# Two-bank gates, one identity product per side, and the delta scan's VectorE and ScalarE programs written out for all 64 tiles

### What does this kernel compute?

```python
# gates: experts' logits from the normalised tokens (7, 8, 8 or 4 + 16 columns)
logits = xn @ gate_w + gate_b

# layer 1, feed-forward: gated delta rule for each of 4 experts, batch and head
def step(S, x):                       # S: [expert, batch, head, 64, 64]
    qt, kt, vt, bt, gt = x
    S = S * jnp.exp(gt)[..., None, None]
    kv = jnp.einsum('bhk,ebhkv->ebhv', kt, S)
    delta = (vt[None] - kv) * bt[..., None]
    S = S + kt[None, :, :, :, None] * delta[..., None, :]
    ot = jnp.einsum('bhk,ebhkv->ebhv', qt * scale, S)
    return (S, ot)
```

### What was edited?

The gates get two PSUM banks of each kind and three buffers for the transposed batch (and for the normalised one), with loops written out; where the transposed stream is kept, it is copied straight into its place. TensorE is two transposes ahead of the logits. In the scan the identity product of a level's swapped half covers both 64-column blocks at once and comes ahead of the products that add to it. VectorE and ScalarE no longer loop in the scan.

```diff
+def gate_pipeline_pe(core, pe, turn, logits):
+    turn(0)
+    turn(1)
+    for b in range(B):
+        logits(b)
+        if b + 2 < B:
+            turn(b + 2)
...
-        xTb = s.sb("xTb", [D, L])
-        pT, pG = s.ps("pT"), s.ps("pG")
+        if ff.xT is None:
+            ring = [s.sb(f"xTb{j}", [D, L]) for j in range(RING)]
+            turned = [ring[b % RING][:] for b in range(B)]
+        else:
+            turned = [ff.xT[:, b * L:(b + 1) * L] for b in range(B)]
+        pT, pG = [s.ps(f"pT{j}") for j in range(2)], [s.ps(f"pG{j}") for j in range(2)]
...
-                    pe.wait_ge(xT_ready, b)
+                    if b > 1:
+                        pe.wait_ge(xT_ready, b - 1)
...
-                turn(0)
-                with pe.Fori(0, B - 1) as b:
-                    turn(b + 1)
-                    logits(b)
-                logits(B - 1)
+                gate_pipeline_pe(core, pe, turn, logits)
...
-                with act.Fori(0, B) as b:
+                for b in range(B):
                     act.wait_ge(xT_there, b + 1)
-                    act.wait_ge(g_there, b)
-                    if ff.xT is not None:
-                        act.wait_ge(xT_kept, b)
-                    nc.scalar.activation(xTb[:], pT[:, 0:L], ACT.Copy).then_inc(xT_ready, 1)
-                    if ff.xT is not None:
-                        act.wait_ge(xT_ready, b + 1)
-                        nc.scalar.activation(ff.xT[:, bass.ds(b * L, L)], xTb[:], ACT.Copy).then_inc(xT_kept, 1)
+                    if b >= RING and ff.xT is None:
+                        act.wait_ge(g_there, b - RING + 1)
+                    nc.scalar.activation(turned[b], pT[b % 2][:, 0:L], ACT.Copy).then_inc(xT_ready, 1)
...
-                feed(0)
-                feed(1)
-                with dve.Fori(0, B - 2) as b:
-                    feed(b + 2)
-                    logits(b)
-                logits(B - 2)
-                logits(B - 1)
+                for b in range(RING):
+                    feed(b)
+                for b in range(B):
+                    logits(b)
+                    if b + RING < B:
+                        feed(b + RING)
...
```

The gates of layers 0 and 3 (`stage_slot_logits`) change in the same way. The scan:

```diff
-                        for j in range(2):
-                            if lv < NL - 1:
+                        if lv < NL - 1:
+                            for j in range(2):
                                 for r in range(2):
                                     nc.tensor.matmul(far[half(1 - r), 1, j, :], swap[half(r), A, j, :], swap[half(r), T, j, :],
                                                      start=True, stop=True)
+                        for r in range(2):
+                            nc.tensor.matmul(far[half(1 - r), 2, :, :], core.ident[half(r), half(r)], swap[half(r), X_],
+                                             start=True, stop=False)
+                        for j in range(2):
                             for r in range(2):
-                                nc.tensor.matmul(far[half(1 - r), 2, j, :], swap[half(r), A, j, :], swap[half(r), X_, j, :],
-                                                 start=True, stop=False)
-                            for r in range(2):
-                                mm = nc.tensor.matmul(far[half(1 - r), 2, j, :], core.ident[half(r), half(r)], swap[half(r), X_, j, :],
-                                                      start=False, stop=True)
+                                mm = nc.tensor.matmul(far[half(1 - r), 2, j, :], swap[half(r), A, j, :], swap[half(r), X_, j, :],
+                                                      start=False, stop=j == 1)
                         mm.then_inc(S["swap_there"], 1)
...
-                for c in range(2):
-                    tile(0, c)
-                with act.Fori(0, PAIRS - 1) as m:
-                    for c in range(2, NCH):
+                for m in range(PAIRS):
+                    for c in range(NCH):
                         tile(m, c)
-                    for c in range(2):
-                        tile(m + 1, c)
-                for c in range(2, NCH):
-                    tile(PAIRS - 1, c)
...
-                for c in range(NCH):
-                    tile(0, c, step)
-                for c in range(2):
-                    tile(1, c, step)
-                FIRST = step.n - PER_PAIR
-                with dve.Fori(1, PAIRS - 1) as m:
-                    loop = Chain(dve, S["chain"], m * PER_PAIR + FIRST)
...
-                for c in range(2, NCH):
-                    tile(PAIRS - 1, c, tail)
+                for m in range(PAIRS):
+                    for c in range(NCH):
+                        tile(m, c, step)
```

More of the change, by code:

```diff
@@ L410, in __init__ @@
         self.c = s.sb("c", [P, NT, 8])
+def gate_pipeline_pe(core, pe, turn, logits):
[5 more added lines that the diff above has]
+            turn(b + 2)
 def stage_gate_logits(core, ff, gate, gate_bias, E, src=None):
     nc = core.nc
+    RING = 3
     with ExitStack() as ctx:
@@ L419, in stage_gate_logits @@
         bias = s.sb("bias", [P, E])
-        xn = s.sb("xn", [P, TB, D])
-        xTb = s.sb("xTb", [D, L])
-        pT, pG = s.ps("pT"), s.ps("pG")
-        w_in, xn_ready, xT_there, xT_ready, xT_kept = (s.sem(n) for n in ("w_in", "xn", "xT_psum", "xT", "xT_kept"))
+        xn = [s.sb(f"xn{j}", [P, TB, D]) for j in range(RING)]
+        if ff.xT is None:
[4 more added lines that the diff above has]
+        pT, pG = [s.ps(f"pT{j}") for j in range(2)], [s.ps(f"pG{j}") for j in range(2)]
+        w_in, xn_ready, xT_there, xT_ready = (s.sem(n) for n in ("w_in", "xn", "xT_psum", "xT"))
         g_there, logit_ready = s.sem("g_there"), s.sem("logit")
@@ L438, in turn @@
                     pe.wait_ge(xn_ready, b * TB + TB)
-                    pe.wait_ge(xT_ready, b)
+                    if b > 1:
+                        pe.wait_ge(xT_ready, b - 1)
                     for t in range(TB):
-                        mm = nc.tensor.transpose(pT[:, t * P:(t + 1) * P], xn[:, t, :], core.ident[0:P, 0:P])
+                        mm = nc.tensor.transpose(pT[b % 2][:, t * P:(t + 1) * P], xn[b % RING][:, t, :], core.ident[0:P, 0:P])
                     mm.then_inc(xT_there, 1)
@@ L445, in logits @@
                     pe.wait_ge(xT_ready, b + 1)
-                    pe.wait_ge(logit_ready, b)
+                    if b > 1:
+                        pe.wait_ge(logit_ready, b - 1)
                     for t in range(TB):
-                        mm = nc.tensor.matmul(pG[0:P, t * E:(t + 1) * E], xTb[:, t * P:(t + 1) * P], w[:],
+                        mm = nc.tensor.matmul(pG[b % 2][0:P, t * E:(t + 1) * E], turned[b][:, t * P:(t + 1) * P], w[:],
                                               start=True, stop=True)
                     mm.then_inc(g_there, 1)
-                turn(0)
-                with pe.Fori(0, B - 1) as b:
-                    turn(b + 1)
-                    logits(b)
-                logits(B - 1)
+                gate_pipeline_pe(core, pe, turn, logits)
             @block.scalar
             def _(act):
-                with act.Fori(0, B) as b:
+                for b in range(B):
                     act.wait_ge(xT_there, b + 1)
-                    act.wait_ge(g_there, b)
-                    if ff.xT is not None:
-                        act.wait_ge(xT_kept, b)
-                    nc.scalar.activation(xTb[:], pT[:, 0:L], ACT.Copy).then_inc(xT_ready, 1)
-                    if ff.xT is not None:
-                        act.wait_ge(xT_ready, b + 1)
-                        nc.scalar.activation(ff.xT[:, bass.ds(b * L, L)], xTb[:], ACT.Copy).then_inc(xT_kept, 1)
+                    if b >= RING and ff.xT is None:
+                        act.wait_ge(g_there, b - RING + 1)
+                    nc.scalar.activation(turned[b], pT[b % 2][:, 0:L], ACT.Copy).then_inc(xT_ready, 1)
             @block.vector
@@ L474, in feed @@
                 def feed(b):
-                    dve.wait_ge(xT_there, b)
+                    if b >= RING:
+                        dve.wait_ge(xT_there, b - RING + 1)
                     for t in range(TB):
                         if src is None:
-                            normalise(core, xn[:, t, :], b * TB + t).then_inc(xn_ready, 1)
+                            normalise(core, xn[b % RING][:, t, :], b * TB + t).then_inc(xn_ready, 1)
                         else:
-                            nc.vector.tensor_scalar(xn[:, t, :], src[:, bass.ds(b * TB + t, 1), :].rearrange("p a c -> p (a c)"),
-                                                    1.0, None, ALU.mult).then_inc(xn_ready, 1)
+                            nc.vector.tensor_scalar(xn[b % RING][:, t, :], src[:, b * TB + t, :], 1.0, None, ALU.mult
+                                                    ).then_inc(xn_ready, 1)
                 def logits(b):
@@ L486, in logits @@
                     if gate_bias is None:
-                        last = nc.vector.tensor_scalar(out, bank_rows(pG, E), 1.0, None, ALU.mult)
```

(52 more changed lines are left out.)

### What did one profiled run look like?

How to read it: one execution, slowest core, us unless ns; L and a number is a source line. 1 busy time by engine, 2 the same in 40 slices (tenths; PEclk the granted TensorE clock), 3 DMA queues, 4 the chain that set the end, 5 groups by cost and what they waited for, 6 DMA issues and landing times. The chain is left out here.

```text
span 4772.8 us, 140946 instructions
## 1 busy us (share of the span) xinstructions
PE 3598.5 (75%) x59892; PEld 2709.1 (57%) x59892; DVE 2365.6 (50%) x5781; ACT 1723.2 (36%) x3144; POOL 1210.2 (25%) x1192
## 2 busy tenths in 40 slices
PE   6511569973999888889988956888499988879626
PEld 5401435552777777777777745666377755546425
DVE  5560242434666666666666644555411127746522
ACT  1100213432555455555555523333233323325212
POOL 0105300003545455454545410000000011011044
PEclk6555756976999999999999978999699988869659
DMA  1213230000010111101011041221100000000134
GB/s 56 60 55 77 55 141 1 2 1 18 25 32 23 41 35 38 41 25 38 25 41 48 15 115 49 77 77 47 37 0 0 0 5 1 1 5 2 27 76 146
DMA packets 134240, 185.84 MB, mean 39 GB/s; under 512 B 19129, under 2 KB 91908, under 8 KB 133572
## 3 DMA queue, kind: packets, MB, share of 16 engines
q1 hardware_dynamic: 109507, 130.34, 9.6%
q0 software_dynamic: 24192, 47.50, 3.2%
HBM read 103.53 MB, written 74.09 MB: 37 GB/s over the span
## 5 line engine op out<-in xcount | busy, mean ns | idle before, releaser
L2221 POOL MEMSET a_zeros<- 128x512 f32 x2 | 1.0, 524 | 1193.9 <-POOLq L180 1193.9
L2968 PE MATMUL d_pB<-d_lev 64*64 64x64 f32 x4096 | 293.3, 221 | 1.5 <-issue 1.3
L2971 PE MATMUL d_pB<-d_lev,ident 64*64 64x64 f32 x4096 | 289.5, 219 | 1.4 <-issue 1.4
L2948 PEld LDWEIGHTS d_pA<-d_lev 64*64 64x64 f32 x4096 | 171.3, 133 | 196.0 <-ACT d_lev L3142 166.9
L2948 PE MATMUL d_pA<-d_lev 64*64 64x64 f32 x4096 | 237.9, 232 | 52.2 <-POOL d_lev L3240 18.3
L634 ACT ACTIVATE f2e_hid<-f2e_pH,f2e_b 128x500 f32<-128x500 f32 x256 | 173.3, 677 | 269.5 <-PE f2e_pH L607 268.4
L3389 DVE TENSOR_TENSOR d_lev<-d_pA,d_lev 128x384 f32<-128x384 f32 x384 | 207.6, 553 | 122.3 <-PE d_pA L2956 122.3
L2956 PE MATMUL d_pA<-d_lev 64*64 64x128 f32 x3072 | 242.6, 273 | 3.4 <-issue 3.4
L597 PEld LDWEIGHTS f2e_pY<-f2e_w,f2e_hid 128*125 128x125 f32 x2048 | 231.7, 188 | 23.1 <-issue 22.1
L3142 ACT ACTIVATE d_lev<-d_pB 128x384 f32<-128x384 f32 x384 | 175.6, 486 | 187.6 <-PE d_pB L2971 187.0
L607 PE MATMUL f2e_pH<-f_xT,f2e_w 128*128 x512 | 227.0, 586 | 18.9 <-DMA f2e_w<-in_L_ffn_w 18.9
(11 more groups left out here) (661 smaller groups left out, 10329.0 us busy)
## 6 DMA issues: line engine op xcount, KB each, us to landing
k_planes<-zero SPq DMA_DIRECT2D x1, 15872.0 KB, 43.8
a_kT<-in_L_attn_k SPq DMA_DIRECT2D x16, 900.0 KB, 4.6
a_vT<-in_L_attn_v SPq DMA_DIRECT2D x16, 900.0 KB, 6.4
d_plane<-k_planes SPq DMA_DIRECT2D x16, 896.0 KB
k_kept<-d_plane SPq DMA_DIRECT2D x8, 896.0 KB
o_kept<-k_kept SPq DMA_DIRECT2D x16, 448.0 KB
tok_xT<-in_xT SPq DMA_DIRECT2D x16, 375.0 KB
f_rows<-f_outbox SPq DMA_DIRECT2D x12, 448.0 KB
```

The costliest lines, as they stand in the source:

```text
L2948: nc.tensor.matmul(near[half(r), 0, j, :], stay[half(r), T, j, :], stay[half(r), A, j, :], start=True, stop=True)
L2968: nc.tensor.matmul(far[half(1 - r), 2, j, :], swap[half(r), A, j, :], swap[half(r), X_, j, :], start=True, stop=False)
L2971: mm = nc.tensor.matmul(far[half(1 - r), 2, j, :], core.ident[half(r), half(r)], swap[half(r), X_, j, :], start=False, stop=True)
```

### How fast was the old version?

| | |
|---|---|
| profiled execution | 4774.54 us, span 4772.8 us, mean granted TensorE clock 0.85 |
| busy, whole span | PE 75%, PEld 57%, DVE 50%, ACT 36%, POOL 25% |
| gate of layer 0, copies out of PSUM start | 191.2 to 219.9 us |
| gate of the delta layer | 1048.6 to 1077.8 us |
| gate of layer 2 | 3382.1 to 3410.8 us |
| gate of layer 3 | 4516.5 to 4545.2 us |
| scan, result of tile 0 to result of tile 63 | 1199.94 to 2779.50 us |
| 1400 to 1600 us, in the scan | PE 181.14, DVE 131.47, ACT 106.57, POOL 105.92 us busy of 200; clock 0.97 |

### What happened to the run time?

Faster: a run takes 1.5% less time than it did.

The changed kernel took 4702.83, 4697.12, 4691.27 and 4702.40 us, a median of 4699.76 us; the kernel before, run beside it, had a median of 4774.53 us. The ratio is 0.9847 with an interval of 0.9802 to 0.9891. The profiled execution took 4702.83 us, its span is 4701.1 us.

What follows compares the result with a forecast made beforehand. TensorE was taken to bound both the new gates' batches (about 1.25 us) and the scan's undisturbed tiles (23.1 to 23.9 us). Gains of 30 + 20 + 5 = 55 us gave 4718 us, 4680 to 4758 in 8 cases of 10.

Steps and rivals of the forecast that it cites:

- the identity product: Scan: one product of 128 columns per side instead of two of 64 gains 0.1 us a tile, 5 us in all.
- three gates: All gates but the first feed-forward one: 0.7 us x 15 batches, some 10 us a gate, 30 us in all.
- VectorE's jumps: Scan: written out, VectorE loses its loop's jump back, about 4 us in each of five tiles, 20 us.
- TensorE's loads as what bounds a batch: Gates: 0.29 us for transposes and 0.96 for logits, about 1.25 us a batch instead of 1.95.
- the first gate gains nothing: First feed-forward gate: done at 221.4 us, but the next stage began at 228.15, behind clearing transfers; no gain.
- The strongest way to the other side: Scan: long programs' fetching stalls TensorE 4 us in one of three of 64 tiles, 85 us; 4800 us; no own chance.

Runs made afterwards that it cites:

- the second measurement: The changed kernel, unaltered, against the kernel before in more rounds: 4712.28 us (11 runs) against 4773.09 (16 runs), ratio 0.9926.

### Why the prediction held, and which of its steps did not

The forecast was 4718 us, 55 us less, with 30 from three gates, 20 from VectorE's jumps and 5 from the identity product. The first measurement gave 4699.8 against 4774.5 us and the second, with 11 and 16 runs, 4712.3 against 4773.1. Both times lie in the range of 4680 to 4758. But the change is worth less than the 55 us: the second measurement's ratio, 0.9926, makes it 35 us, and its runs fall into a short and a long group, whose means lie 31 us (4738.7 and 4707.8) and 29 us (4777.6 and 4748.7) apart. So the number held in part by luck. The sum left out a loss of 35 us in the scan, which took back all that was won there, and chance in the clock made the difference of the medians larger than what the change is worth, 75 us in the first measurement.

**The main cause of the gain is the gates.** With the gates alone changed the kernel took 4714.6 us against 4753.8, 39 us less; with the scan alone changed 4752.3, nothing. The kernel before did one batch at a time around a single buffer, 1.9 us for each. With two banks and three buffers the prediction saw TensorE's loads as what bounds a batch, at 1.25 us; they run without a gap (0.47 and 0.96 us in the trace, overlapping) at 1.13 us a batch. The copies out of PSUM start within 17.0 us, not 29.2 or 28.7, in each of three gates: 12.2 + 11.7 + 11.7 = 36 us, where 30 was forecast. In all five traces with the new gates they start within 17.0 us, in both with the old ones within 28.7 to 29.2. That the first gate gains nothing also held: its stage ends with transfers that clear memory, at 226.58 us against 228.15, and only ScalarE's idle time grew, from 7.55 to 19.52 us.

**VectorE's jumps: right.** The prediction gave the loop's jump back 4 us in each of five tiles. The tile behind it took 27.18 us in the mean of five and takes 23.54 written out, 5 x 3.64 = 18 us, where 20 was forecast.

**The identity product: small, as forecast.** The prediction gave one product of 128 columns in place of two of 64 a gain of 0.1 us a tile, and 5 us in all (0.1 us in 64 tiles would be 6). The wide product takes 280 ns, 61 more than one of the two did. With the old products put back undisturbed tiles took 0.1 to 0.2 us more, and the scan 1592.2 instead of 1587.5 us; that last difference, 4.7 us, is hardly more than the 3.9 us by which one scan program differed between two traces (1579.6 and 1583.4).

**The step that failed: the scan's price for writing out ScalarE's program was put at nothing.** The prediction priced the loss of loops and never asked what constants do to the waits. Ahead of the decays' exponential stand two waits, for the result product (long done) and for the decay product, and a table load of 1.28 us. In the loop the load came behind the wait for the result product alone and ran under TensorE's decay product. Written out, the wait for the decay product comes ahead of the load, and load and exponential follow the product one behind the other, 0.60 us later. ScalarE then came late to the levels' evictions; TensorE's waits for them rose from 8.8 to 39.2 us. With the two waits swapped and nothing else, the load ran early again, these waits were 11.8 us, the fourth tile of a pair went from 23.82 to 23.16 us, and the scan took 1552.5 instead of 1587.5 us. So 35 us were lost here, more than the 18 and 5 won, and the scan as a whole gained nothing (1579.6 us before). This could be read ahead of the change: in the last six tiles of the kernel before, which ScalarE ran outside its loop, four loads wait 0.60 us for the decay product, as 46 of the 47 do in the changed kernel. The Trainium skill, in "ScalarE: Activation LUTs", section "What ACT_TABLE_LOAD costs", puts a load at 1283 ns and a drain of 1380 ns beside it. The trace has 1283 ns, but no such drain: the load starts 0.02 us after the eviction ahead of it ends (1647.90 + 0.49 to 1648.41).

**Also left out: the clock of an unchanged stage.** In the first two profiles 38 of the 72 us lay in the layer-1 attention, which no line of the change touches. There the granted clock stood near 0.6, between the levels of 1.2 and 2.4 GHz and mostly at the lower, with TensorE busy 95% of the time, and rose to 0.93 at 725 us in the changed kernel and only at 830 us in the kernel before. From the attention's first reciprocal to the next stage it took 352 us with the late rise and 314 with the early one. Neither kernel owns either rise. The changed kernel with swapped waits had the late one (353 us), and the kernel before with only its later scan changed, the same program up to there, had the early one (317 us). In 16 runs the kernel before gave 7 times 4731 to 4752 us and 9 times 4772 to 4782, and 11 runs of the changed one gave 7 of the short kind. Of the four runs in the first measurement three of the kernel before were of the long kind (4773, 4776 and 4789 us) and none of the changed one, and so 75 us were measured where 30 to 35 are the change's. That the two groups of runs are the two rises fits the sizes and the traces, but no untraced run shows it; and whether the new gates make the early rise more frequent is not shown either. The Trainium skill, in "TensorE: Matmul & The Clock Gate", section "What's actually happening", says that the monitor's window runs free of the kernel, so that the point of rise differs between runs of one kernel, by 500 ns either way. The runs agree that it differs, but here by about 100 us, and the measurement decides. What decides between early and late here stays open; no run varied it. Nor is it shown what gave the 7.8 us in unchanged stages between the gate of layer 2 and that of layer 3.

**The strongest way to the other side**, the long programs' fetching stalling TensorE in one tile of three, did not come. TensorE's stalls on issue of over 2 us in the scan are seven before and seven after, 25.7 and 25.0 us in all, and the scan's program alone took no more time than the kernel before.

### What carries over to other kernels?

Before a loop is written out, look where the waits stand afterwards: here, with constants, the late wait landed on a table load that used to run ahead of it. What mended it here was the wait for what is long done written last, next to the activation, and the late one ahead of it; check in the trace that the load starts with no releaser.

When a trace shows a gain, set the starts of all stages side by side first. What lies in stages without a changed line need not be the change's, and more runs of both kernels, compared group with group where they fall in groups, tell what it is worth.

A stage whose end hangs on a transfer gives nothing for a faster pipeline; this could be read from one row ahead of the change.

### What did the runs show of the hardware that was not expected?

The granted clock of TensorE stayed near 0.6 for over 100 us (from about 700 to 830 us) while TensorE was busy 95% of the time, and then rose to 0.93 within the same stage; in other runs of that stage's code it rose at 725 us, and once at 750. That is worth up to 38 us of the 352 that this stage takes with the late rise.

The jump back of VectorE's loop, whose body is eight tiles of the scan, left VectorE 2.47 us on issue and cost the tile 3.6 us in the mean, five times; ScalarE's first jump back, ahead of the third tile of pair 1 where VectorE has none, cost nothing that can be seen (23.10 us).

The order in which two waits are written ahead of an exponential decided whether its table load of 1.28 us ran under TensorE's work or behind it: 35 us in 64 tiles (1587.5 and 1552.5 us). The loads started 0.02 us behind the instruction ahead of them where their wait was over.
